# Windowed attention over 64-token windows: four-quarter score products, softmax divided before the turn, norms folded into the exponential

### What does this kernel compute?

```python
qkv = h @ wqkv                       # h: (b, 1024, 128), wqkv: (128, 3 * 512)
q = l2norm(q) * qs
k = l2norm(k) * ksc                  # l2norm over the 64 channels of a head
q, k = rotary_xpos(q, k)             # t * cos * scale + rotate_half(t) * sin * scale
...
bk, bv = (look_around(bk), look_around(bv))      # this window and the one before: 128 keys
sim = jnp.einsum('bhwid,bhwjd->bhwij', bq, bk)
mask = (i < j) | (i > j + WINDOW) | (j == -1)
sim = jnp.where(mask, -jnp.finfo(sim.dtype).max, sim)
attn = jax.nn.softmax(sim, axis=-1)
out = jnp.einsum('bhwij,bhwjd->bhwid', attn, bv)
x = x + o @ wo
```

### What does the change do?

The function is rewritten.

- Scores: GpSimd no longer lays out masked queries. Each head's 64 channels and each window's 64 queries make a product of their own, on a 64x64 quarter of TensorE: 16 products of 128 columns for a tile where there were 8.
- Norm: the queries stay unnormalised. The inverse norms of q, gathered by a narrow product and turned to one column per head, become the scale of the exponential. The bound on the sum of squares becomes a bias of the logarithm. Only k is multiplied by its inverse norm, all on VectorE.
- Softmax: the exponential also accumulates its row sums, VectorE inverts them, and GpSimd divides the probabilities before they are turned.
- Values: the product's output is already the turned one (channels by tokens), in 16 products of 64 columns for a tile; the copy with division, the second turn and the ones column are gone.
- The probabilities are turned by 8 transposes of 128x128, as before.
- Values of the next batch are projected between the output products of this one, and the split of its input is done inside the tile loop. The shifted copy of the values is made by DMA.
- The hardware loops over batches and tiles are written out.

```diff
-VF = HF * (DF + 1)
+VF = HF * DF
...
+LN_BIAS = 1e-26
+KW = 2 * WIN
+NORM_CAP = 1e12
...
-def local_attention(nc, tag, W, y, sh, tables, blocks, ident, head_mask, masks, norm_bias):
+def local_attention(nc, tag, W, y, sh, tables, dc, ident, masks, norm_bias, ln_bias):
...
+            @block.sync
+            def _(sp):
+                for b in range(NB):
+                    for j in range(2):
+                        t0, t1 = 4 * j, min(4 * j + 4, NI - 1)
+                        sp.wait_ge(v_done, NI * b + 4 * j + 4)
+                        if b > 0:
+                            sp.wait_ge(av_done, NH2 * (b - 1) + 2 * min(4 * j + 5, NI))
+                        if b == 0 and j == 0:
+                            sp.wait_ge(init, 2)
+                        sp.dma_start(v_mid[WIN:P, t0:t0 + 4, :], v[0:WIN, t0:t0 + 4, :]).then_inc(mid_in[j], 16)
+                        sp.dma_start(v_mid[0:WIN, t0 + 1:t1 + 1, :], v[WIN:P, t0:t1, :]).then_inc(mid_in[j], 16)
...
+                def squares_k(u):
+                    b = u // NU
+                    ku = u // 2
+                    pe.wait_ge(sq_done, u + 1)
+                    if ku % NK >= 2:
+                        pe.wait_ge(ln_done, ku - 1)
+                    else:
+                        pe.wait_ge(v_done, NI * (b + 1) - 1 + ku % NK)
+                    nc.tensor.matmul(bank[4 + ku % 2][:, :], blocks, sqk[:, ku % 2, :], start=True, stop=True).then_inc(kss_mm, 1)
...
+                def squares_q(b, j):
...
                     for r in range(4):
-                        nc.tensor.matmul(bank[e][:, r * KW:(r + 1) * KW], qm[:, 4 * e + r, :],
-                                         k[:, r, bass.ds(i * QT + QT - WIN + e * WIN, KW)],
-                                         start=True, stop=True).then_inc(s_done, 1)
...
+                        last = nc.tensor.matmul(bank[6][32 * r:32 * r + 32, :], zsel, sqq[:, r, :], start=True, stop=True)
+                    last.then_inc(qn_mm, 1)
+
+                def turn_norms(b, j):
...
+                    for i in range(4):
+                        last = nc.tensor.matmul(bank[7][:, i * HF:(i + 1) * HF], qn[:, 1, i * QT:(i + 1) * QT], sel8,
+                                                start=True, stop=True)
+                    last.then_inc(qt_mm, 1)
...
+                def scores(H):
+                    b = H // NH2
...
+                    if H % NH2 >= 2:
+                        pe.wait_ge(max_done, 4 * H - 4)
...
+                    for rr in range(2):
+                        r = 2 * hf + rr
+                        for z in range(2):
+                            rows = slice(z * WIN, (z + 1) * WIN)
+                            for e in range(2):
+                                c0 = i * QT + e * WIN
+                                last = nc.tensor.matmul(bank[2 * hf + z][e * WIN:(e + 1) * WIN, rr * KW:(rr + 1) * KW],
+                                                        q[rows, r, c0:c0 + WIN], k[rows, r, c0:c0 + KW], start=True, stop=True)
+                    last.then_inc(s_done, 1)
...
+                def turn(H):
+                    b = H // NH2
+                    i, hf = slot(H)
+                    if H % NH2 >= 2:
...
+                    for p in range(2):
+                        pe.wait_ge(pn_done, 2 * H + p + 1)
+                        for c in (2 * p, 2 * p + 1):
+                            last = turn_block(bank[4 + hf], c, pr[:, H % RP, c, :])
+                    last.then_inc(t_done, 1)
...
+                def turn_block(to, c, block):
+                    return nc.tensor.transpose(to[:, c * QT:(c + 1) * QT], block, ident)
...
+                def values(H):
+                    g, b = H // 2, H // NH2
+                    i, hf = slot(H)
+                    pe.wait_ge(ev_done[hf], g + 1)
...
+                    for rr in range(2):
+                        r = 2 * hf + rr
+                        for e in range(2):
+                            for z in range(2):
+                                hd, c0 = 2 * r + z, (2 * rr + z) * QT + e * WIN
+                                last = nc.tensor.matmul(
+                                    bank[6 + g % 2][z * WIN:(z + 1) * WIN, r * QT + e * WIN:r * QT + (e + 1) * WIN],
+                                    (v if e else v_mid)[:, i, hd * DF:(hd + 1) * DF], prT[:, hf, c0:c0 + WIN],
+                                    start=True, stop=True)
+                    last.then_inc(av_done, 1)
...
-                with nc.tensor.Fori(0, NB) as b:
...
+                for b in range(NB):
...
+                            project(NU * b + n + 1)
+                        if n % 2 == 1:
+                            squares_k(NU * b + n)
+                        if n == 8:
+                            squares_q(b, 0)
+                        if n == 12:
+                            turn_norms(b, 0)
+                    squares_q(b, 1)
+                    h0 = NH2 * b
+                    scores(h0)
+                    scores(h0 + 1)
+                    turn_norms(b, 1)
+                    for H in range(h0, h0 + NH2):
+                        if H + 2 < h0 + NH2:
+                            scores(H + 2)
+                        turn(H)
+                        if H > h0:
+                            values(H - 1)
+                    if b + 1 < NB:
+                        output(b, 0)
+                        value_product(b + 1, 0)
+                        values(h0 + NH2 - 1)
+                        for t in range(1, 6):
+                            value_product(b + 1, t)
+                        output(b, 1)
+                        for t in range(6, NI):
+                            value_product(b + 1, t)
+                    else:
+                        values(h0 + NH2 - 1)
+                        output(b, 0)
+                        output(b, 1)
...
+                def exponential(H, c):
+                    i, hf = slot(H)
+                    act.wait_ge(bias_done, H + 1)
+                    if H >= 2:
+                        act.wait_ge(rs_done, 2 * H - 2)
+                    if H % NH2 >= RP:
+                        act.wait_ge(t_done, H - RP + 1)
+                    nc.scalar.activation(pr[:, H % RP, c, :], ms[:, H % 2, c, :], ACT.Exp, bias=nb[:, H % 2, c:c + 1],
+                                         scale=rnq[:, i, 4 * hf + c:4 * hf + c + 1], accum_out=den[:, H % 2, c:c + 1]
+                                         ).then_inc(exp_done, 1)
...
+                for b in range(NB):
+                    if b == 0:
...
+                    h0 = NH2 * b
+                    inverse_norm_q(b, 1)
+                    for c in range(4):
+                        exponential(h0, c)
+                    for H in range(h0, h0 + NH2):
+                        for c in range(4):
+                            if H + 1 < h0 + NH2:
+                                exponential(H + 1, c)
+                            if c == 1 and H % 2 == 1 and H - h0 >= 3:
+                                leave_out(H // 2 - 1)
+                        if H % 2 == 0:
+                            evacuate(H)
+                    if b + 1 < NB:
+                        leave_values(b + 1, 0)
+                        leave_out(NI * b + NI - 1)
+                        for t in range(1, NI):
+                            leave_values(b + 1, t)
+                    else:
+                        leave_out(NI * b + NI - 1)
...
-                def bound(b, n):
-                    dve.wait_ge(ss_mm, NU * b + n + 3)
-                    dve.wait_ge(ln_done, NU * b + n + 1)
-                    nc.vector.tensor_scalar(ss[:, n % 2, :], bank[4 + n % 2][:, :], TINY, None, ALU.max).then_inc(ss_done, 1)
-
...
-                def middle_values(b):
-
-                    for t in range(NI):
-                        dve.wait_ge(v_done, NI * b + t + 3)
-                        nc.vector.tensor_copy(v_mid[WIN:P, t, :], v[0:WIN, t, :]).then_inc(mid_done, 1)
-                        if t + 1 < NI:
-                            nc.vector.tensor_copy(v_mid[0:WIN, t + 1, :], v[WIN:P, t, :]).then_inc(mid_done, 1)
...
+                def scale(ku):
...
+                    nc.vector.scalar_tensor_tensor(out=k[:, r, WIN + j * TILE:WIN + (j + 1) * TILE], in0=rn[:, ku % 2, :],
+                                                   scalar=NORM_CAP, in1=tsum[:, ku % 4, :], op0=ALU.min, op1=ALU.mult
+                                                   ).then_inc(k_done, 1)
...
+                def leave_norms(b, j):
...
+                    nc.vector.tensor_scalar(rnq[:, 4 * j:4 * j + 4, :].rearrange("q i h -> q (i h)"), bank[7][:, 0:4 * HF],
+                                            NORM_CAP, None, ALU.min).then_inc(rnq_done, 1)
...
+                def maximum(H, c):
...
+                        dve.wait_ge(exp_done, 4 * H - 7 + c)
+                    z, rr = c % 2, c // 2
```

(163 more changed lines are left out.)

353 lines of the change are left out of this document (161 added, 192 removed).

### What does the profiler show before the change?

One profiled execution on the slowest core, in us unless ns is written; L12 is line 12 of the kernel. 1 busy time (PEld: TensorE's weight loads), 2 busy tenths in 40 slices (PEclk: granted clock), 3 DMA queues, 4 the chain that ended last, 5 costly groups with the idle time before them and its releaser, 6 DMA issues. The chain is left out here.

```text
span 2711.9 us, 44296 instructions
## 1 busy us (share of the span) xinstructions
PE 2234.9 (82%) x12012; PEld 1421.4 (52%) x12012; DVE 2003.6 (74%) x5078; ACT 1294.4 (48%) x2291; POOL 952.1 (35%) x744
## 2 busy tenths in 40 slices
PE   7968787769999975999985877887876888888877
PEld 3322232247777733777743646564632556565633
DVE  4558888658888855888848878777735878787844
ACT  4234553436666631444444554545453635454544
POOL 0059999520000033444424352525200515252400
PEclk9879999969999986999997999899997989898999
DMA  1022222221211035222010000000000000000000
GB/s 57 2 94 93 93 93 94 93 65 32 63 32 63 1 110 180 48 49 54 23 59 9 1 0 0 0 0 0 0 24 8 1 1 0 0 0 0 0 0 31
DMA packets 40583, 100.21 MB, mean 37 GB/s; under 512 B 4072, under 2 KB 13056, under 8 KB 39488
## 3 DMA queue, kind: packets, MB, share of 16 engines
q1 hardware_dynamic: 40416, 98.28, 11.4%
HBM read 82.67 MB, written 16.12 MB: 36 GB/s over the span
## 5 line engine op out<-in xcount | busy, mean ns | idle before, releaser
L572 DVE TENSOR_TENSOR_SCAN ms_st<-ms_ring,ms_inp 128x1024 f32<-128x1024 f32 x128 | 289.4, 2283 | 49.0 <-POOL ms_inp L539 34.7
L607 PE MATMUL ms_p_y<-ms_st,k_consts 128*128 128x512 f32 x512 | 260.0, 636 | 76.7 <-DVE ms_st L572 76.5
L539 POOL TENSOR_TENSOR ms_inp<-ms_w,ms_Bb 128x1024 f32<-128x1024 f32 x128 | 296.3, 2367 | 8.6 <-DVE ms_st L572 8.6
L1856 POOL TENSOR_TENSOR at_oT<-at_oT 128x512 f32<-128x512 f32 x128 | 164.7, 1287 | 337.3 <-DVE at_oT L1726 337.2
L1680 ACT ACTIVATE at_ss<-at_ms,at_nmx 128x128 f32<-128x128 f32 x512 | 169.1, 391 | 226.0 <-DVE at_nmx L1788 225.9
L835 ACT ACTIVATE mo_hid<-mo_p_up,b_gw 128x512 f32<-128x512 f32 x256 | 169.3, 692 | 133.5 <-PE mo_p_up L82 132.8
L1842 POOL TENSOR_TENSOR at_lns<-at_q,d_dc 128x512 f32<-128x512 f32 x128 | 136.5, 1069 | 261.4 <-PE at_bank L1571 258.6
L82 PE MATMUL at_bank<-at_sh_hi,d_qk_w_hi 128*128 128x512 f32 x256 | 142.8, 558 | 94.6 <-DVE at_sh_lo L75 84.0
L607 PEld LDWEIGHTS ms_p_y<-ms_st,k_consts 128*128 128x128 f32 x512 | 92.0, 196 | 244.0 <-DVE ms_st L572 169.2
L506 ACT ACTIVATE ms_ring<-a_delta 128x1024 f32<-128x1024 f32 x128 | 131.5, 1028 | 184.1 <-DVE ms_st L572 175.0
L1319 ACT ACTIVATE ba_pT<-ba_p_t 128x512 f32<-128x512 f32 x240 | 133.0, 595 | 163.2 <-PE ba_p_t L1203 161.3
(11 more groups left out here) (242 smaller groups left out, 5378.3 us busy)
## 6 DMA issues: line engine op xcount, KB each, us to landing
ms_Bb<-B_scratch SPq DMA_DIRECT2D x16, 2048.0 KB
mo_wb<-w_scratch SPq DMA_DIRECT2D x8, 2048.0 KB
qk_scratch<-rq_hi SPq DMA_DIRECT2D x32, 256.0 KB, 4.4
c_kst<-qk_scratch SPq DMA_DIRECT2D x16, 416.0 KB
c_qx<-qk_scratch SPq DMA_DIRECT2D x64, 104.0 KB
bw_w_full<-in_W SPq DMA_DIRECT2D x2, 2048.0 KB
qk_scratch<-rq_lo SPq DMA_DIRECT2D x16, 256.0 KB, 4.5
k_x<-in_xT SPq DMA_DIRECT2D x1, 2048.0 KB, 8.7
```

Of the source, the lines that this page charges most:

```text
L539: nc.gpsimd.tensor_tensor(inp[:, at % NI, :], w[:, c, :], Bb[:, q % 2, i, :], ALU.mult).then_inc(inp_done, 1)
L572: nc.vector.tensor_tensor_scan(st[:, at % NT, :], ring[place(b, k) % ND][:, :], inp[:, at % NI, :], 0.0, ALU.mult, ALU.add).then_inc(st_do ...
L607: last = nc.tensor.matmul(p_y[:, c, a, :], ident, st[:, at % NT, a * TILE:(a + 1) * TILE], start=False, stop=n == NS - 1)
L1856: nc.gpsimd.tensor_tensor(tsum[:, n % 4, :], turned[:, n % 2, 0, :], turned[:, n % 2, 1, :], ALU.add).then_inc(sum_done, 1)
```

### What were the times without the change?

| what | value |
|---|---|
| three executions | 2697.6, 2709.51, 2711.75 us |
| profiled execution | 2713.57 us |
| its span in the trace | 2711.9 us |
| granted TensorE clock, mean of the span | 0.921 |
| TensorE matmul busy | 2234.9 us, 82% |
| VectorE busy | 2003.6 us, 74% |
| ScalarE busy | 1294.4 us, 48% |
| GpSimd busy | 952.1 us, 35% |
| the two calls of `local_attention` | 1443 to 1962 us and 2084 to 2606 us |

### What happened to the run time?

Run time went down by 11.4%.

| | kernel before | changed kernel |
|---|---|---|
| executions, median | 2710.57 us (four, 2697.6 to 2711.75) | 2400.84 us (four, 2396.69 to 2406.13) |
| ratio | | 0.8862, 95% interval 0.883 to 0.8894 |
| span of the profiled execution | 2711.9 us | 2395.0 us |
| granted TensorE clock, mean | 0.921 | 0.936 |

What follows compares the result with a forecast made beforehand. VectorE was taken to bound the tiles, with ScalarE leading afterwards. Tile loop 17, units 6 and values 8 us a batch, less 1 for q's norm chain, gave 30, eight times 240 us off 2709.5: 2470 us, range 2400 to 2560.

Steps and rivals of the forecast that it cites:

- the tile loop: Loop over a batch's tiles: 5.2 us expected for a tile, so the loop falls from 60 to about 43 us.
- VectorE bounded the tiles before: Tile loop of the kernel before: VectorE, busy 50.8 of 60 us, bounds the tiles, about 7.3 us each.
- ScalarE would lead after it: Tile of the changed kernel: ScalarE leads at about 4.2 us, with VectorE at 3.7 us.
- the allowance of 1 us for the chain through VectorE, GpSimd and TensorE: Tile: maximum, exponential, inverse sum, division and turn form a longer chain, so 5.2 us expected over ScalarE's 4.2.
- narrow products need not queue: TensorE in a tile: 40 products instead of 28, but small tiles need not queue, at 0.05 us per narrow product.
- The feared case: Tiles: quarters and 64-column products cost as full ones, GpSimd chain exposed; 8 us a tile, about 2730 us; chance of slower 0.03.
- The units: Units before the tiles: TensorE feeds them at 2.2 us each once VectorE's work shrinks, some 6 us off a batch.
- The values and the edge: Value products moved between the output products, with no serial copies behind them: about 8 us off a batch.
- The norm chain of q: Norm of the queries: its chain takes 1 us a batch off the gain.

### Why was the prediction right on the direction and low on the gain?

**Main cause.** Forecast were 2470 us, with a range from 2400 to 2560; the kernel took 2400.84, just inside the range. The gain is 309.7 us, in eight batches of 38.7 us. The largest part is the tile loop. Freed from VectorE's divisions of the output and half of its time for reciprocals, it runs at ScalarE's pace: 4.78 us a tile in place of 6.76, and 40.9 us a batch in place of 57.5, which is 16.6 us less. ScalarE is busy for all of the 4.78 us. The 16 units fall from 42.6 to 35.7 us. The rest, 14.4 us a batch, is the value part and the batch edge, which fall from 29.9 us together to 15.5. These three make 37.9 us in the batch looked at, and about 38 in the mean of the batches.

**That VectorE bounded the tiles before: right, with little room behind it.** With half of the divisions left out of the kernel before (77 us of VectorE's time), 52.3 us came off, a tile took 6.3 us, and VectorE began to wait 0.47 us a tile for the scores. The rewritten tile gets below 6.3 us. It also drops the masked queries and the second turn, and the exponentials no longer wait for the maxima (109 us in a call, 2.5 after); what each of these is worth was not tested.

**That ScalarE would lead after it: right; its size was low.** I put ScalarE at 4.2 us a tile, and the tile at 5.2 with something for the longer chain. ScalarE takes 4.78, and the tile is exactly that. Two errors cancelled, which is luck: the loop was forecast 17 us shorter and came 16.6 us shorter. The first error is the exponential, priced at 0.33 us with its sum, the mean of the kernel before. It takes 0.48. From start to start in a row, exponentials come every 0.29 us in the kernel before, every 0.385 with a scale that is a number of its own for every row, and every 0.48 with the sums read as well. The two terms I wrote down, 8 x 0.33 and 2 x 0.6, also make 3.84 and not 4.2, so the 4.2 held 0.36 us for which I gave no price. The second error is the allowance of 1 us for the chain through VectorE, GpSimd and TensorE. It was not needed: ScalarE has no idle time in the tile. With the sums left out the kernel took 2372.31 us, 28.5 us less; with 67 us of work added to VectorE it took 2405.94, 5.1 us more. The 60 us from which the loop was to fall were a stretch of the trace; the loop took 57.5.

The Trainium skill, page "ScalarE: Activation LUTs", section "What ACT_TABLE_LOAD costs", says that an activation with fixed scale and bias takes 186 ns + 0.833 ns for each element of a row, and that each operand given as one number per row adds about 93 ns. For 128 elements I estimate from these figures 386 ns with one such operand and 479 ns with two. The traces agree within 4%: 391 ns in the kernel before, where only the bias was one, and 495 ns in the changed kernel, where the scale is too (482 ns without the sums).

**That narrow products need not queue: right.** I argued from 0.05 us for each of 1920 products on a 128x32 strip. In the changed kernel 1024 score products on 64x64 quarters filled 45.5 us, 0.044 us each, and the timeline has 16 of them in 0.67 us. The Trainium skill, page "TensorEngine Tiling (Array Packing)", section "The Solution", says that the array can be used as four independent 64x64 tiles; the trace agrees, since 16 of these products fill 0.67 us where four full-size transposes of 128 columns fill 0.92. The feared case, 8 us a tile, needed the quarters to cost as much as full products. Its time was also added up wrongly: 8 tiles of 8 us are 4 us a batch over the 60, and with the 13 us a batch forecast for the other terms it gives about 2637 us, faster than before, and not the 2730 that I wrote. Only tiles of about 9 us would have eaten the gains elsewhere.

**The units: right.** I had TensorE feed them at 2.2 us each, 6 us a batch less. A batch's 16 units took 35.7 us, 2.2 each, 6.9 us less.

**The values and the edge: the term that was mis-sized.** I gave 8 us a batch for the values moved between the output products with no serial copies behind them, and it was 14.4; eight times 6.4 is 51 us, most of the 70 us by which the forecast gain of 240 us was short. I had seen the copies and the serial place of the values, and had no term for the edge between batches. Of the 14.4 us, 5.8 are the value part, which even in its old place is that much shorter (12.5 to 6.7 us), 7.3 are the edge without the values (17.4 to 10.1), and 1.3 come from the new place. The experiments sort it:
- The place of the values is worth little. With the value products back in a part of their own the kernel took 2409.66 us, 8.8 us more, 1.1 us a batch. They cost about the same at the edge as between units and tiles: 5.4 us of edge in place of a part of 6.7 us.
- The value part itself got cheaper. From its first product to the first scores it takes 14.4 us before and 7.5 us in the kernel with the values moved back. VectorE's shift copies are a part of that: leaving them out of the kernel before took 34.3 us off (23 to 51 by the interval), of which the trace places 27 in this part. Most of the rest of the gap is a wait of TensorE for ScalarE's first copy out, 3.2 us before and 0.9 with the values moved back in the changed kernel. Before, that copy comes behind the inverse norms of the last four units, all of k, of which two wait for VectorE's bound on the sum; in the changed kernel the bound is gone and units of q and k alternate. No run tested this by itself.
- The edge got shorter, from 17.4 to 10.1 us without the values. Splitting the next input inside the tile loop is worth 2.6 us an edge: with the split moved back it cost 15.7 us for six. The remainder, 4.7 us an edge, was not isolated by a run. The trace of the kernel before shows two things there that make up about as much. At the turn of the hardware loop VectorE is idle for 2.6 to 3.3 us before its first cast, 2.9 on average, and the profile shows nothing that it waits for. And TensorE's clock is lower in part: the 16 output products last 7.0 to 9.6 us at these edges, 8.9 on average, where 16 at 2.4 GHz last 7.0. First that cast, then two windows, at the edge and in the value part.

```profile
2481.32 0.43 DVE L70 CAST at_sh_hi<-d_sh 128x512 fp32r x1 [2.82 <-issue]
```

```profile
2467.50:2481.00 13.50, 10.17 (x20) 4.33 (x18) 1.38 (x2) 1.88 (x2) 0.00 (x0) 0.75 0.00 1
...
2524.00:2541.00 17.00, 11.74 (x38) 8.92 (x37) 12.83 (x23) 7.75 (x14) 7.37 (x6) 0.71 0.00 0
```

Granted clock 0.75 and 0.71, a mixture of 1.2 and 2.4 GHz, where the changed kernel has 1.00 at its edge with TensorE busy 16.0 of 16 us. At the edge of this window the 16 output products lasted 9.58 us. In the value part the lower clock cost nothing, since the copies set its length: 14.4 us in batches at either clock. With the copies left out it did cost: 11.0 us at 2.4 GHz, and 12.2 to 13.1 where the clock fell.

**The norm chain of q** (1 us a batch taken off the gain) does not show as idle time: ScalarE does it behind the last unit while VectorE takes the first maxima.

### What carries over to other kernels?

When work leaves the engine that bounds a loop, price the next engine's loop from what its instructions will be, operands and accumulations included, and not from what they were: 0.15 us an exponential was the difference here. Cut a repeated part by marks in the timeline and give the edges a term of their own; here the values and the edge made 30 of 130 us and over a third of the gain. And test which engine bounds with work added and work taken away, both: 67 us added to VectorE cost 5, and 46 us taken from ScalarE gave only 28.5, which says how near the next limit is.

### What was unexpected of the hardware?

- TensorE's clock fell to 1.2 GHz in the value part in five of eight batches of the kernel before and in four of eight with the shift copies left out, each time behind the same 3.2 us without a product (matmuls of 0.63 us). In the other batches the same gap was followed by matmuls of 0.40 us at 2.4 GHz. Between equal batches of one execution the clock is thus not predictable from the gap alone. In the two kernels with the values moved back the gap in that place was 0.9 us, and the clock did not fall in it in any batch. Behind a gap of 1.9 us at the edge it fell at one of six edges, for 3.4 us.
- Reading the accumulated sum is an instruction of its own on ScalarE that is listed with 0.20 us but lengthens the row of exponentials by 0.09 us each (0.48 us from start to start with it, 0.385 without).
